# Five lines of a piecewise-linear maximum as a relu chain in PSUM, the other lines written to SBUF

**Profiler page.** One profiled execution on the slowest core, in us unless ns is written; L12 is line 12 of the kernel. 1 busy time (PEld: TensorE's weight loads), 2 busy tenths in 40 slices (PEclk: granted clock), 3 DMA queues, 4 the chain that ended last, 5 costly groups with the idle time before them and its releaser, 6 DMA issues.

```text
span 1588.6 us, 17413 instructions
## 1 busy us (share of the span) xinstructions
PE 1204.9 (76%) x6306; PEld 671.3 (42%) x6306; DVE 1251.8 (79%) x2270; ACT 1036.4 (65%) x1253; POOL 649.9 (41%) x235
## 2 busy tenths in 40 slices
PE   1977996878699879989499677777777789973343
PEld 1544656878577656666354321111211122211222
DVE  5765566898533484457889699999999999997998
ACT  2054335766433333334455489999999999999996
POOL 0000640000000000000000069999999999997675
PEclk9986998999699999999699799999999999995555
DMA  6800000000000000000000142222222222210000
GB/s 244 308 3 14 1 1 27 1 1 1 1 1 1 1 1 1 1 1 1 1 1 1 31 178 106 105 94 97 103 106 106 106 106 106 106 53 0 1 0 27
DMA packets 20173, 81.17 MB, mean 51 GB/s; under 512 B 5371, under 2 KB 9347, under 8 KB 11139
## 3 DMA queue, kind: packets, MB, share of 16 engines
q1 hardware_dynamic: 19510, 75.85, 13.1%
q10 hardware_dynamic: 576, 4.19, 0.7%
HBM read 76.47 MB, written 1.47 MB: 49 GB/s over the span
## 4 chain that ended last, share of the span: by engine, by line
PE 36%; DVE 31%; issue 18%; ACT 12%; DMA 2%; POOL 1%; ACTq 0%; DVEq 0%; POOLq 0%; SPq 0%
DVE mask L1795 15%; ACT ps L1246 7%; PE ps L730 7%; PE ps L770 4%; PE ps L751 4%; PE ps L825 3%; PE ps L816 3%; PE ps L542 2%; PE ps L649 1%; PE ps L561 1%; DVE xn L1496 1%; ACT xn L1121 1%; DVE XT L1500 1%; DMA arena<-in_adjT 1%; DVE stats L1272 1%
## 5 line engine op out<-in xcount | busy, mean ns | idle before, releaser
L1795 DVE SCALAR_TENSOR_TENSOR mask<-ps,w_Wt,mask 128x1024 f32<-128x1024 f32 x424 | 505.7, 1271 | 1.5 <-PE ps L889 1.5
L1212 ACT ACTIVATE ps<-ps,wstep 128x1024 f32<-128x1024 f32 x488 | 497.5, 1106 | 11.0 <-PE ps L889 8.1
L889 PE MATMUL ps<-arena,seld 96*128 96x512 bf16 x976 | 292.2, 384 | 77.8 <-ACT ps L1212 73.9
L486 POOL TENSOR_SCALAR arena<-arena,w_Wt 128x2048 f32<-128x2048 f32 x50 | 271.6, 5433 | 4.9
L459 POOL PARTITION_ALL_REDUCE arena<-arena x2 | 0.7, 372 | 546.5 <-DVE arena L1443 546.5
L730 PE MATMUL ps<-arena,xn 128*128 128x195 bf16 (+1 forms) x768 | 189.4, 281 | 37.5 <-DVE XT L1500 29.7
L889 PE MATMUL ps<-arena,selx 96*128 96x512 bf16 x544 | 164.1, 385 | 29.5 <-DVE mask L1795 26.8
L889 PEld LDWEIGHTS ps<-arena,seld 96*128 96x128 bf16 x976 | 65.3, 98 | 277.1 <-ACT ps L1212 250.6
L730 PE MATMUL ps<-arena,XT 128*128 128x195 bf16 (+1 forms) x640 | 159.2, 289 | 0.0
L1121 ACT ACTIVATE xn<-arena 128x1024 bf16<-128x1024 f32 (+1 forms) x128 | 118.8, 933 | 59.9 <-PE ps L730 59.6
L1835 DVE TENSOR_TENSOR arena<-arena,ps 128x1024 f32<-128x1024 f32 x112 | 128.2, 1215 | 7.2 <-ACT ps L1246 6.9
(11 more groups left out here) (338 smaller groups left out, 2134.2 us busy)
## 6 DMA issues: line engine op xcount, KB each, us to landing
mask<-dif_dram SPq DMA_DIRECT2D x25, 1024.0 KB, 4.7
xn<-dif_dram SPq DMA_DIRECT2D x13, 1024.0 KB, 4.7
arena<-dif_dram SPq DMA_DIRECT2D x13, 1024.0 KB, 4.6
arena<-in_adjT SPq DMA_DIRECT2D x12, 1024.0 KB, 8.5
arena<-in_adjT ACTq DMA_DIRECT2D x4, 1024.0 KB, 9.5
arena<-arena SPq DMA_DIRECT2D x12, 128.0 KB, 2.5
w_w1e<-in_w1e SPq DMA_DIRECT2D x1, 1024.0 KB
arena<-in_w2e SPq DMA_DIRECT2D x1, 1024.0 KB, 4.9
```

What stands on the lines that cost most here:

```text
L486: pool.tensor_scalar(pool_max, pool_max, W["Wt"][:, 3, D - KP + k + 1:D - KP + k + 2], None, ALU.max).then_inc(pool_step_d, 1)
L889: m = mm(ps[:, bank + b, :], sel.broadcast_to([3 * GF, P]), xg[:, g, c * BLK:(c + 1) * BLK], start=start, stop=True, skip_group_check=True)
L1212: A(state, state, ACT.Relu, bias=wstep[:, f, d + 1:d + 2]).then_inc(chain_act, 1)
L1795: V.scalar_tensor_tensor(dst, src, w, dst, ALU.add, ALU.max).then_inc(max_step, 1)
```

**Starting point.**

| what | value |
|---|---|
| time, three runs | 1593.6, 1593.45, 1587.79 us (median 1593.45) |
| profiled execution | 1590.33 us, its span 1588.6 us |
| busy over the span | TensorE 1204.9, VectorE 1251.8, ScalarE 1036.4, GpSimd 649.9 us |
| first VectorE step of the hull stage | starts at 1439.39 us |
| GpSimd in a unit (lines 514 to 517) | four passes of 2.36 us |
| projection of unit 0 (line 984), clock 0.50 | 16 TensorE instructions, 3.79 us |
| granted TensorE clock, 1430 to 1440 us | 0.50, TensorE busy 5.16 us of 10 |

**Task.**

```python
t = jnp.max(xx[:, None, :] + Wt[None, :, :], axis=-1) + bt
z = t[:, :, None]
cvx = jnp.max(z * sl_cvx[None] + of_cvx[None], axis=-1)     # 8 lines, max
ccv = jnp.min(z * sl_ccv[None] + of_ccv[None], axis=-1)     # 8 lines, min
...
trop = s * cvx + (1.0 - s) * ccv                            # s = sigmoid(alpha), per feature
classical = gelu(xf @ Wc + bc)
g = sigmoid(xf @ Wg + bg)
fused = g * trop + (1.0 - g) * classical
out = fused @ Wd + bd                                       # 2048 x 512 -> 2048 x 128, added to x
```

**Patch.** Part of side 0 is computed in another way, by `max(line 0, line 1) = relu(line 0 - line 1) + line 1`, repeated. For units 1 to 7, TensorE multiplies `acc` by a diagonal matrix that holds a slope difference, adding it into PSUM; ScalarE applies the relu in place with the difference of offsets as its bias; after four such steps and a fifth product the PSUM state holds the maximum of lines 0 to 4, without its last offset. VectorE adds that offset in its first step, and takes lines 5 to 7 from SBUF. Line 0 of side 1 is a diagonal product as well. The states of both sides lie in PSUM (banks 0 to 3 for side 0, by parity of the unit, 4 and 5 for side 1), and the last step of each writes `hull` in SBUF. Unit 0 has no chain: ScalarE writes line 0 of its side 0, and VectorE does seven steps. ScalarE writes its lines into a ring of three SBUF buffers; from unit 3 on GpSimd writes lines 5 to 7 of side 0. VectorE does the three (in unit 0 seven) steps of side 0 first and then the seven of side 1. GpSimd makes the 24 diagonal matrices of 128x128 before the max stage.

```diff
@@ -330,7 +330,44 @@
         c_ps = sem("c_ps"); c_read = sem("c_read");
         chain_ps = sem("chain_ps"); chain_act = sem("chain_act")
         row_of_x = sem("row_of_x"); max_step = sem("max_step"); merged = sem("merged")
-        line_ps = sem("line_ps"); line_used = sem("line_used"); base_ready = sem("base_ready"); rest_ready = sem("rest_ready"); 
+        rest_ready = sem("rest_ready"); diag_ready = sem("diag_ready")
+        base_ready = sem("base_ready"); base_ps = sem("base_ps"); line_made = sem("line_made"); pool_line = sem("pool_line")
+        hull_step = sem("hull_step"); hchain_ps = sem("hchain_ps"); hchain_act = sem("hchain_act")
+
+        CHAINED = 5
+        step_slope = W["b0"][:, 0:FT * (CHAINED + 1)].rearrange("p (f k) -> p f k", f=FT)
+        step_offs = W["b0"][:, FT * (CHAINED + 1):FT * 2 * CHAINED].rearrange("p (f k) -> p f k", f=FT)
+        HU = 2 * FT
+        POOL_FROM = 3
+        hull_ops = [(u, side, p) for u in range(HU) for side in range(2) for p in range(1 if side or not u else CHAINED, PP)]
+        act_lines = [o for o in hull_ops if o[1] or o[0] < POOL_FROM]
+        pool_lines = [o for o in hull_ops if not o[1] and o[0] >= POOL_FROM]
+        STEP = {o: i + 1 for i, o in enumerate(hull_ops)}
+        SIDE_DONE = {(u, side): STEP[u, side, PP - 1] for u in range(HU) for side in range(2)}
+        CHAIN_ORDER = [(1, 0), (1, 1), (1, 2), (2, 0), (1, 3), (2, 1), (1, 4)]
+        for u in range(1, HU):
+            CHAIN_ORDER += [c for c in ((u + 1, 2), (u + 2, 0), (u + 1, 3), (u + 2, 1), (u + 1, 4)) if c[0] < HU]
+        RELU_ORDER = [c for c in CHAIN_ORDER if c[1] < CHAINED - 1]
+        CHAIN_AT = {c: i + 1 for i, c in enumerate(CHAIN_ORDER)}
+        RELU_AT = {c: i + 1 for i, c in enumerate(RELU_ORDER)}
+        LR = 3
+        line_ring = [W["w1e"][:, 0:HALF], W["w1e"][:, HALF:N], arena[:, 6 * HALF:7 * HALF]]
+        xn_flat = xn[:, :, :].rearrange("p t d -> p (t d)")
+        pool_ring = [[res[:, HALF:N], pool_max[:, 0:HALF], pool_max[:, HALF:N]], [xn_flat[:, 0:HALF], xn_flat[:, HALF:N], res[:, 0:HALF]]]
+        diag_homes = ([W["w1m"][:, k * P:(k + 1) * P] for k in range(4)] + [W["w2m"][:, k, :] for k in range(4)] +
+                      [W["win"][:, k * P:(k + 1) * P] for k in range(5)] + [W["woutT"][:, k * P:(k + 1) * P] for k in range(2)] +
+                      [W[w][:, 0:P] for w in ("W0T", "W1n", "W2n", "wlin", "wqT", "wkT", "WVu", "vbias", "blin")])
+
+        def diag(f, k):
+            return diag_homes[f * (CHAINED + 1) + k]
+
+        def hull_unit(u):
+            return u // 2, slice(u % 2 * HALF, (u % 2 + 1) * HALF)
+
+        def upper_state(u):
+            return ps[:, 2 * (u % 2):2 * (u % 2) + 2, :].rearrange("p b n -> p (b n)")
+
+        lower_state = ps[:, 4:6, :].rearrange("p b n -> p (b n)")
         fuse_step = sem("fuse_step"); fused_ready = sem("fused_ready")
         bd_added = sem("bd_added"); f_ps = sem("f_ps"); x_summed = sem("x_summed")
 
...
+
+            def diagonals():
+
+                pool.wait_ge(lines_table, 8)
+                pool.wait_ge(x_ready, 6)
+                for f in range(FT):
+                    for k in range(CHAINED + 1):
+                        i = pool.tensor_scalar(diag(f, k), ident[:], step_slope[:, f, k:k + 1], None, ALU.mult)
+                i.then_inc(diag_ready, 1)
+            diagonals()
 
             def tropical():
...
 
-                def base(u):
-
-                    f, cols = u // 2, slice(u % 2 * HALF, (u % 2 + 1) * HALF)
-                    for side in range(2):
-                        pool.tensor_scalar(hull[:, u % 2, side, :], acc[:, f, cols], slope[:, side, f, 0:1], offs[:, side, f, 0:1],
-                                           ALU.mult, ALU.add).then_inc(base_ready, 1)
+                def lines(u):
+
+                    f, cols = hull_unit(u)
+                    if u >= POOL_FROM + 2:
+                        pool.wait_ge(hull_step, SIDE_DONE[u - 2, 0])
+                    pool.wait_ge(merged, 4 if u > POOL_FROM else 2)
+                    for k, p in enumerate(range(CHAINED, PP)):
+                        pool.tensor_scalar(pool_ring[u % 2][k], acc[:, f, cols], slope[:, 0, f, p:p + 1], offs[:, 0, f, p:p + 1],
+                                           ALU.mult, ALU.add).then_inc(pool_line, 1)
                 pool.wait_ge(lines_table, 4)
-                pool.wait_ge(base_ready, 2)
-                pool.wait_ge(chain_ps, CHAIN_STEPS)
-                pool.wait_ge(max_step, DVE_STEPS)
-                pool.wait_ge(chain_act, CHAIN_STEPS - 2)
-                base(1)
-                for u in range(2 * FT - 1):
-                    f, cols = u // 2, slice(u % 2 * HALF, (u % 2 + 1) * HALF)
+                for u in range(HU - 1):
+                    f, cols = hull_unit(u)
                     t = hull[:, u % 2, 0, :]
                     pool.wait_ge(c_read, 2 * FT + u + 1)
-                    pool.wait_ge(line_used, 2 * (PP - 1) * (u + 1))
+                    pool.wait_ge(hull_step, SIDE_DONE[u, 1])
                     then(pool.tensor_tensor(t, t, hull[:, u % 2, 1, :], ALU.add))
                     then(pool.tensor_tensor(t, t, CL[f][:, cols], ALU.subtract))
                     then(pool.tensor_tensor(t, t, G[f][:, cols], ALU.mult))
                     pool.tensor_tensor(acc[:, f, cols], t, CL[f][:, cols], ALU.add).then_inc(fused_ready, 1)
-                    if u >= BASE_ACT - 2 and u + 2 < 2 * FT:
-                        pool.wait_ge(fused_ready, u + 1)
-                        pool.wait_ge(merged, 4 if u + 2 >= 2 * (FT - 1) else 2)
-                        base(u + 2)
+                    if POOL_FROM <= u + 3 < HU:
+                        lines(u + 3)
                 f, cols = FT - 1, slice(HALF, N)
                 pool.wait_ge(c_read, 4 * FT)
                 pool.wait_ge(fused_ready, 2 * FT - 1)
...
                 pe.wait_ge(max_step, DVE_STEPS)
-                for u in range(2 * FT):
+                pe.wait_ge(merged, 2)
+                pe.wait_ge(chain_act, CHAIN_STEPS - 2)
+                pe.wait_ge(diag_ready, 1)
+
+                def line(out, u, k, start):
+
+                    f, cols = hull_unit(u)
+                    for b in range(2):
+                        m = mm(out[:, b * BLK:(b + 1) * BLK], diag(f, k), acc[:, f, cols][:, b * BLK:(b + 1) * BLK],
+                               start=start, stop=True, skip_group_check=True)
+                    return m
+
+                def base(u):
+
+                    if u:
+                        pe.wait_ge(hull_step, SIDE_DONE[u - 1, 1])
+                    if u >= HU - 2:
+                        pe.wait_ge(merged, 4)
+                    line(lower_state, u, CHAINED, True).then_inc(base_ps, 1)
+
+                def upper(u, k):
+
+                    if u >= HU:
+                        return
+                    if k:
+                        pe.wait_ge(hchain_act, RELU_AT[u, k - 1])
+                    else:
+                        if u >= 2:
+                            pe.wait_ge(hull_step, SIDE_DONE[u - 2, 0])
+                        if u >= HU - 2:
+                            pe.wait_ge(merged, 4)
+                    line(upper_state(u), u, k, k == 0).then_inc(hchain_ps, 1)
+                base(0)
+                upper(1, 0)
+                gate(0)
+                upper(1, 1)
+                upper(1, 2)
+                upper(2, 0)
+                upper(1, 3)
+                upper(2, 1)
+                upper(1, 4)
+                for u in range(1, HU):
+                    base(u)
+                    upper(u + 1, 2)
+                    upper(u + 2, 0)
+                    upper(u + 1, 3)
                     gate(u)
-                    if u:
-                        down(u - 1)
-                down(2 * FT - 1)
+                    upper(u + 2, 1)
+                    upper(u + 1, 4)
+                    down(u - 1)
+                down(HU - 1)
...
-                act.wait_ge(lines_table, 4)
+                made = 0
+
+                def lines(count):
+
+                    nonlocal made
+                    for _ in range(count):
+                        u, side, p = act_lines[made]
+                        f, cols = hull_unit(u)
+                        if made >= LR:
+                            act.wait_ge(hull_step, STEP[act_lines[made - LR]])
+                        if u >= HU - 2:
+                            act.wait_ge(merged, 4)
+                        A(line_ring[made % LR], acc[:, f, cols], ACT.Identity,
+                          bias=offs[:, side, f, p:p + 1], scale=slope[:, side, f, p:p + 1]).then_inc(line_made, 1)
+                        made += 1
+
+                def relu(u, k):
+
+                    if u >= HU:
+                        return
+                    act.wait_ge(hchain_ps, CHAIN_AT[u, k])
+                    A(upper_state(u), upper_state(u), ACT.Relu, bias=step_offs[:, u // 2, k:k + 1]).then_inc(hchain_act, 1)
+
```

(123 more changed lines are left out.)

**Estimate beforehand.** VectorE and ScalarE together were taken to bound the hull stage before; after, three engines at 14 to 15 us a unit. Units of 15.5 to 16 us, unit 0 at 18 to 20 us: about 130 against 146 us, 1577 us, range 1556 to 1622.

**After the run.** Change in run time: +0.3%.

The changed kernel takes 1596.07 us (median of 20 runs, 1591.48 to 1600.99), the kernel before 1592.62 us (20 runs). The ratio is 1.003, with a 95% interval of 1.0016 to 1.0045. The kernel is slower by 0.3%, where 1577 us and a gain had been forecast. The profiled execution took 1599.02 us, its span 1597.3 us.

What follows compares the result with a forecast made beforehand.

Steps and rivals of the forecast that it cites:

- an assumed 146 us to 130 us: Whole hull stage: about 146 us before the change, 18 us for each of eight units, and about 130 us after it.
- the term of 18 to 20 us for unit 0: Hull stage, first unit: forecast to take 18 to 20 us in the changed kernel.
- 122 us for ScalarE: Hull stage, ScalarE: 69 lines into SBUF, 28 relus and 9 other passes, 122 us, hardly less than before.
- 14 to 15 us each: Hull stage, each unit: three engines each need 14 to 15 us.
- some loss at a cold start: Start of the hull stage: some loss, given no size of its own, within about 130 us.
- not 15.5 to 16: Hull stage, a unit after unit 0: forecast at 15.5 to 16 us.
- The allowance for their handing over: Hull stage units: engines needing 14 to 15 us hand over in order with three-line ring; unit put at 15.5 to 16 us.
- Price of a step: Hull stage, VectorE: 1.28 us for each dependent step, against 1.21 us for a step of the old pairs.
- 108 us had been forecast: Hull stage, VectorE: 84 remaining steps at 1.28 us, 108 us; additions and merge bring it to 119 us.
- TensorE regained the full clock: Hull stage: TensorE, kept busy by the new products, was expected at full clock after the first unit or two.
- 3.8 and 1.8 us had been assumed: Hull stage, TensorE: one product of 1024 columns takes 3.8 us at clock 0.50 and 1.8 us at full clock.
- The way to the other side that I had named: Hull stage: relu waits keep the clock at 0.50, TensorE's 220 us set the stage, kernel about 1650 us; chance of slower 0.23.

**Why the prediction was wrong.**

The forecast was 1577 us and a gain; measured were 1596.07 us and a loss of 0.3%. It took the hull stage, which runs in eight units of 1024 tokens, from an assumed 146 us to 130 us. By the traces it went from 141.7 us to 149.4 us. The difference to the forecast is about 24 us: 13 us in unit 0, 4 us in unit 1, 3 us in units 2 to 7, and 4 us in the time before the change.

**Main cause: unit 0.** The forecast gave it 18 to 20 us. It took 32.1 us, where it had taken 18.2 us before. In unit 0 ScalarE has all fourteen lines to write, as the chain has no part in this unit yet, and within it also six relus for units 1 and 2, each behind a product of TensorE. It takes its instructions in program order, so while a relu waits (3.5, 1.2, 4.0 and 0.6 us, 9.3 us in all), the lines that VectorE needs now are not written. With the six relus left out, unit 0 took 19.3 us and the kernel 1584.33 us, 13 us less. With six passes of the same size made on data that was there, unit 0 took 23.0 us: 9.1 us of the loss were the waits, 3.7 us the passes themselves. The step that failed is the term of 18 to 20 us for unit 0. I had added up each engine's work over the whole stage, 122 us for ScalarE, and spread it over the units as 14 to 15 us each, and for unit 0 had put on only some loss at a cold start. ScalarE was busy for 22.9 us in unit 0 alone, and its waits came on top. The chain is worked one to two units ahead, so its start-up falls on the one unit that gets nothing from it. The Trainium skill says in "TensorE: Matmul & The Clock Gate", section "Architectural detail: the array is 16× 32×32, not 1× 128×128", that ScalarE's queue is a strict FIFO; this trace agrees, with a line behind a relu that waited 4.0 us, and VectorE idle for 4.95 us for it.

**Unit 1: 19.6 us, not 15.5 to 16.** VectorE's merge of GpSimd's maximum, 2.3 us, falls in this unit, and VectorE waited 3.0 us for a line that stood behind a relu. The relu's product stood in TensorE's order behind one that waited for the end of unit 0 and then ran at half clock. With these two products exchanged in TensorE's order, in all units, unit 1 took 16.9 us.

**Units 2 to 5: 16.4 to 17.1 us, not 15.5 to 16.** The forecast's account of the work was nearly right here: in units 2 to 4 TensorE was busy 14.4 us a unit, ScalarE 14.1 us and VectorE 13.5 us, where 14 to 15 us each had been forecast. The allowance for their handing over was too small. ScalarE's ring of three buffers is full with lines of the minimum while VectorE takes three steps with GpSimd's lines, and VectorE misses lines for 2.3 us later in the unit. In the changed kernel ScalarE idled 1.8 us for a product and then 1.5 us for a free buffer. I first took TensorE's order to be the reason. With that order exchanged ScalarE idled 3.4 us for the buffer alone and units 3 and 4 stayed at 16.4 us, so that was not the limit there. With a fourth buffer and the last lines moved up between the relus, units 3 to 6 took 14.31 us, and the kernel 1585.22 us, 11 us less than the changed kernel. Which of these two edits did more is open.

**Price of a step.** The forecast priced a step of the kernel before, where maximum and minimum alternate, at 1.21 us and one that needs its neighbour's result at 1.28 us. Measured from start to start they are 1.14 and 1.335 us. The 1.21 us was VectorE's busy time of 128.2 us plus 7.2 us of idle time over 112 steps, and 3.8 us of the idle time lay ahead of the first step; so the starting point was 141.7 us and not 146 us. In the kernel before, with nothing changed but the order of its lines and steps, so that each step needs the one right before it, the kernel took 1607.04 us, 15 us more. So 28 steps at 1.14 us were taken off, 32 us, and the order of those that are left took some 13 us of it back (an estimate: 68 of the 84 steps need their neighbour, at 0.185 us each). That leaves about 109 us for the 84 steps, where 108 us had been forecast: the error was in the price of before. The Trainium skill says in "VectorE: DVE Perf Modes", section "The DRAIN you can't avoid", of eight tensor_copy instructions that a semaphore after each "costs nothing extra here". No run here shows steps without a semaphore. Here both orders signal after each step, and what cost 0.185 us, for a step of 128x1024 f32, was to wait for the operation right before and not for the one before that.

**What held.** TensorE regained the full clock: the granted clock was 1.00 in units 2 to 4 with 43.3 us busy of 50.0, where it had been 0.50 to 0.61 before. A product of 1024 columns took 3.78 us at half and 1.88 us at full clock, where 3.8 and 1.8 us had been assumed. The way to the other side that I had named, a clock that stays at half and 1650 us, did not come; the loss came by another way, which I had not named. Half clock did matter in unit 0, at a granted 0.77. In the run with TensorE's order exchanged the product for unit 2, after the same instructions and the same wait, found the full clock; the granted clock of unit 0 was 0.92 there, and it took 28.5 us.

That the start relus and the supply of lines are separate losses that add up is shown by the last run: without the start relus and with the ring of four the units took 124.1 us and the kernel 1574.46 us, ratio 0.9874 to before. The hull stage also began 1 us later in the profiled execution of the changed kernel. That says nothing of the change: in the traces of the five kernels made from it, whose program ahead of the stage is the same, the stage began anywhere from 1430.47 to 1441.45 us.

**What to carry to other kernels.**

Price a software pipeline that runs units ahead by its first unit, not by its mean: list what each engine must do there, in its own order, and look for a pass of the next unit that stands in front of one of this unit and waits for a third engine. When work moves from one engine to a chain over three, a ring that was deep enough for a lockstep of two may be too short, or its lines may come in the wrong order: look for an engine that waits for a free buffer early in a unit and starves its consumer late in the same unit. Before two independent chains on VectorE are put one after the other, price each step at its dependent interval.

**What the runs showed of the hardware.**

A VectorE step of 128x1024 f32 started every 1.14 us when it waited for the step before the last, and every 1.335 us when it waited for the step right before. It was so with the state in SBUF and the line in PSUM (a unit of fourteen steps and an addition took 19.42 us in the one order and 17.20 us in the other) and with the state in PSUM and the line in SBUF.

TensorE's clock was not the same in executions with the same order of TensorE's instructions to that point. After a wait of 3.69 us a product ran at half clock in the changed kernel (3.78 us) and at full clock in the one with TensorE's order exchanged (1.98 us); in the one with the ring of four, after 3.70 us, it ran at half clock (3.78 us). What decided it is open. After a wait of 8.52 us, at the end of unit 0 of the changed kernel, the next product took 3.78 us, half clock again.
